# A second bank of sums in an attention pass, a split store in the prelude, and two moves, in an eight-layer graph network on one core

**Profiler page.** The page is one execution under the profiler, slowest core; times in us unless marked ns, Lnnn a source line. Parts: engine busy times, 40 slices in busy tenths (PEclk is TensorE's granted clock), DMA queues, the critical chain, the costliest instruction groups (busy, mean ns, idle before and its releaser), DMA issues. The chain is left out here.

```text
span 4930.8 us, 84285 instructions
## 1 busy us (share of the span) xinstructions
PE 3999.8 (81%) x19937; PEld 3088.3 (63%) x19938; DVE 2517.1 (51%) x6908; ACT 874.4 (18%) x2674; POOL 2941.7 (60%) x3001
## 2 busy tenths in 40 slices
PE   6887698877787896988599999986899998655569
PEld 3654376655554794765388888733677777555555
DVE  4433232225554226544356565468777777444444
ACT  2100000000000452000033333300122221222222
POOL 2777677767777443777654555263655564477750
PEclk8988799988877898999899999987999999777779
DMA  4333344434333225444322333165322232478740
GB/s 115 113 111 111 93 116 124 141 117 118 111 110 107 66 64 170 122 128 140 105 74 68 72 76 86 36 144 135 86 72 75 80 84 69 130 238 249 235 134 21
DMA packets 339633, 548.03 MB, mean 111 GB/s; under 512 B 87321, under 2 KB 244458, under 8 KB 339224
## 3 DMA queue, kind: packets, MB, share of 16 engines
q0 software_dynamic: 143584, 378.99, 27.7%
q1 hardware_dynamic: 152056, 132.58, 9.4%
q10 hardware_dynamic: 43840, 34.77, 2.4%
HBM read 450.52 MB, written 95.42 MB: 111 GB/s over the span
## 5 line engine op out<-in xcount | busy, mean ns | idle before, releaser
L1262 POOL DMA_INDIRECT rows<-table,src_c x1960 | 1862.9, 950 | 914.8 <-issue 607.6
L1454 PE MATMUL bank<-rows,sel 128*125 x3840 | 1181.0, 424 | 154.2 <-SPq L1274 99.4
L1454 PEld LDWEIGHTS bank<-rows,sel 128*125 128x125 f32 x3840 | 690.0, 205 | 357.6 <-issue 299.7
L1262 POOL DMA_INDIRECT rows<-attention_table,src_c x392 | 434.4, 1108 | 335.9 <-PE bank L1454 174.5
L1452 PEld LDWEIGHTS bank<-ident 128*125 128x125 f32 x1840 | 322.8, 192 | 289.5 <-SPq L1279 248.2
L2830 POOL DMA_INDIRECT rows<-table,src_c x392 | 370.6, 945 | 205.7 <-issue 112.1
L1452 PE MATMUL bank<-ident 128*125 128x125 f32 x1840 | 392.5, 296 | 121.8 <-SPq L1279 108.1
L1321 DVE SCALAR_TENSOR_TENSOR y<-bank,inv,y 125x256 f32 x244 | 117.8, 483 | 519.7 <-PE bank L1454 510.6
L1454 PE MATMUL bank<-rows,scratch 128*125 x1040 | 315.6, 419 | 72.9 <-SPq L1274 35.8
L2881 DVE TENSOR_TENSOR_SCAN weights_t<-scratch,weights_t,bank 128x512 f32<-128x512 bf16 x196 | 240.2, 1267 | 256.4 <-PE bank L2913 256.4
L1323 DVE TENSOR_TENSOR y<-bank,y 125x256 f32 (+1 forms) x366 | 155.7, 425 | 413.1 <-PE bank L1454 412.5
(11 more groups left out here) (518 smaller groups left out, 6476.3 us busy)
## 6 DMA issues: line engine op xcount, KB each, us to landing
scanned<-weights_t SPq DMA_DIRECT2D x98, 512.0 KB, 4.0
rows<-table,src_c POOLq DMA_INDIRECT x2352, 2.8
scratch<-src_rows SPq DMA_DIRECT2D x98, 256.0 KB, 4.0
scratch<-bars SPq DMA_DIRECT2D x98, 128.0 KB, 4.8
table<-stage ACTq DMA_DIRECT2D x107, 112.0 KB
weights_t<-in_L_ffn_W SPq DMA_DIRECT2D x16, 512.0 KB, 4.6
rows<-attention_table,src_c POOLq DMA_INDIRECT x392, 2.8
rows<-expert_outs SPq DMA_DIRECT2D x25, 224.0 KB
```

Of the source, the lines that this page charges most:

```text
L1262: pool.indirect_dma_start(out=m.rows[:, n * GW:n * GW + table.shape[1]], out_offset=None, in_=table, in_offset=bass.IndirectOffsetOnAxis(a ...
L1454: ins = nc.tensor.matmul(acc, m.sel[hot_row][:, s, :], rows, start=(s == 0), stop=(s == GT - 1))
```

**Starting point.**

| what | value |
|---|---|
| median of 3 runs | 4931.86 us (4927.04 to 4936.63) |
| profiled execution: time, span | 4932.61 us, 4930.8 us |
| mean granted clock of TensorE | 0.904 of full speed |
| busy: PE, PEld, DVE, ACT, POOL | 81%, 63%, 51%, 18%, 60% of the span |
| one middle period of the attention pass | 30.16 us (the copies at L2579 start at 3724.45 and 3754.61) |
| the periods of it that are alike | 22, from 3543 to 4177 us |

**Task.**

```python
x = x + _L2_gnn_ref(_layernorm(x), edge_index, W, att_src, att_dst, bias)   # softmax over a node's edges
x = x + _L2_ffn_ref(_layernorm(x)[None], router_w, router_b, W1, b1, W2, b2)[0]  # best expert of 32
```

**Patch.** Five edits. (1) The attention pass adds its sums into banks 0 and 5 in turn; a visit waits for the adding of the visit two before, except the first of a period, which waits for all before it. The passes with one or three banks keep their waits. (2) To free bank 5, the hidden units' expert numbers go to columns of bank 4; TensorE issues `choose` ahead of the first hidden part, ScalarE copies its result to `m.rt` in SBUF ahead of the first ReLU, and VectorE's masks read that copy. (3) The prelude stores from four buffers, each block by two DMAs. (4) The router pass ranks its second-last block behind the last block's entry and rows, as all others. (5) The zeroing of the sums in `sage_tiles` stands behind the first two tiles' copies.

```diff
-        self.xn, self.stage = [m.xn, m.xn2], [m.stage, m.h]
+        self.xn, self.stage = [m.xn, m.xn2], [m.stage, m.h, m.h2, m.xs2]
...
-        if t >= 2:
-            act.wait_ge(S(f"stored_{t % 2}"), 16 * (t // 2))
-        nc.scalar.copy(self.stage[t % 2][:, 0:D], self.table_bank[t % 2]).then_inc(S("staged"), 1)
+        if t >= 4:
+            act.wait_ge(S(f"stored_{t % 4}"), 32 * (t // 4))
+        nc.scalar.copy(self.stage[t % 4][:, 0:D], self.table_bank[t % 2]).then_inc(S("staged"), 1)
         act.wait_ge(S("staged"), t + 1)
-        act.dma_start(self.table[t * NB:(t + 1) * NB, :], self.stage[t % 2][:, 0:D]).then_inc(S(f"stored_{t % 2}"), 16)
+        by_parts(act, self.table[t * NB:(t + 1) * NB, :], self.stage[t % 4][:, 0:D], S(f"stored_{t % 4}"))
...
-            for odd in range(2):
-                sp.wait_ge(S(f"stored_{odd}"), 16 * ((BLOCKS + 1 - odd) // 2))
+            for n in range(4):
+                sp.wait_ge(S(f"stored_{n}"), 32 * ((BLOCKS + 3 - n) // 4))
...
+        after_alone = 2 % len(accs)
+        acc_of = lambda i: i % len(accs)
...
-                collect(v, d, 2)
+                collect(v, d, after_alone)
...
-                    before = 2 if len(accs) == 1 else 1 if i < 2 else 0
-                    sum_up(ready + i, groups[i], i % 3, i, i % 2, "onehot", "message", d * STEP + (i + 1), ready + (i + before))
+                    before = 2 if len(accs) == 1 or i < 3 - len(accs) else 1 if len(accs) == 2 or i < 2 else 0
+                    sum_up(ready + i, groups[i], acc_of(i), i, i % 2, "onehot", "message", d * STEP + (i + 1), ready + (i + before))
...
-        t, ending = d + 1, type(d) is int and d == BLOCKS - 2
-        if ending:
-            rank_dve(dve, S, d)
+        t = d + 1
         all_in()
         enter_dve(dve, S, t)
         add(0)
         normalize_dve(dve, S, t)
         add(1)
-        if not ending:
-            rank_dve(dve, S, d)
+        rank_dve(dve, S, d)
...
-            nc.vector.memset(m.y[:, :], 0.0).then_inc(S("emptied"), 1)
             turned(0)
             turned(1)
+            nc.vector.memset(m.y[:, :], 0.0).then_inc(S("emptied"), 1)
...
-    hidden_bank, chosen, hidden_numbers = [m.bank[1], m.bank[2]], m.bank[4][:, 0:NB], m.bank[5][:, 0:16]
+    hidden_bank, chosen, hidden_numbers = [m.bank[1], m.bank[2]], m.bank[4][:, 0:NB], m.bank[4][:, 256:272]
...
+        pe.wait_ge(S("constants"), 5)
...
-                dve.wait_ge(S("chosen"), d + 1)
+                dve.wait_ge(S("chosen_kept"), d + 1)
             dve.wait_ge(S("hidden"), d * 4 + b + 1)
...
-                ins = nc.vector.scalar_tensor_tensor(ht, chosen, of_hidden[:, q:q + 1], ht, ALU.is_equal, ALU.mult)
+                ins = nc.vector.scalar_tensor_tensor(ht, m.rt[:, :], of_hidden[:, q:q + 1], ht, ALU.is_equal, ALU.mult)
...
+        act.wait_ge(S("chosen"), d + 1)
+        nc.scalar.copy(m.rt[:, :], chosen).then_inc(S("chosen_kept"), 1)
         relu(0)
...
+        choose()
         hidden(0)
-        choose()
         visit(0)
...
-              primes=("stage", "norm_turned", "next_turned", "own_kept", "added"))
+              primes=("stage", "norm_turned", "next_turned", "own_kept", "added"), accs=[m.bank[0], m.bank[5]])
```

More of the change, by code:

```diff
@@ L1318, in collect @@
                 of_block = sums[:, bass.ds(d * YW, columns)]
-                acc = accs[k % len(accs)][0:NB, 0:columns]
+                acc = accs[k][0:NB, 0:columns]
                 if kind == "mean":
@@ L1362, in add @@
                     if beside:
-                        collect(ready + i, blocks[i], i % 3)
+                        collect(ready + i, blocks[i], acc_of(i))
                         prepare(d + 1, following, i)
@@ L1400, in _ @@
             for i in range(STEP):
-                collect(i, blocks[i], i % 3)
+                collect(i, blocks[i], acc_of(i))
                 if kind == "attention" and i + 2 < STEP:
@@ L1458, in alone @@
                 pe.sem_inc(S("turn_PE"), 1)
-                sum_up(v, found(pe, v)[0], 2, STEP, 0, "alone", "alone_message", v + 1, v + 2)
+                sum_up(v, found(pe, v)[0], after_alone, STEP, 0, "alone", "alone_message", v + 1, v + 2)
             registers = registers_of(pe)
@@ L1485, in _ @@
                 groups[i] = group_of(pe, opening, i, groups.get(i - 1))
-                sum_up(i, groups[i], i % 3, i, i % 2, "opened", "opened_message", i + 1, i + 2 if len(accs) == 1 else max(i, 1))
+                sum_up(i, groups[i], acc_of(i), i, i % 2, "opened", "opened_message", i + 1, i + 2 if len(accs) == 1 else max(i + 3 - len(accs), 1))
             read(pe, registers, 0)
@@ L1900, in pe_tile @@
     def pe_tile(pe, S, d, visit, ahead, close):
-        t, ending = d + 1, type(d) is int and d == BLOCKS - 2
+        t = d + 1
         visit(0)
         counts_pe(pe, S, d)
-        if ending:
-            places_pe(pe, S, d)
         visit(1)
@@ L1911, in pe_tile @@
         visit(3)
-        if not ending:
-            places_pe(pe, S, d, start=not close)
+        places_pe(pe, S, d, start=not close)
         visit(4)
```

**Effect.** The edit saved 0.6% of the run time.

The changed kernel takes 4899.66 us, median of 4 runs (4897.13 to 4905.86), against 4931.59 before (now 4 runs): a ratio of 0.994 with a 95% interval of 0.9928 to 0.9952, 31.9 us less. A time of 4896 and a range of 4885 to 4912 were forecast. The profiled run has a span of 4904.1 us (4905.86 us of time), so it lies 6.2 above the median, and its span is 26.7 shorter than that of before.

The account below looks back on a forecast made before the run. It took an attention period as VectorE's own work plus three waits, repeated 22 times. Attention 31, prelude 3.0 and router 2.2 sum to 36.2 off 4932.6, so 4896 us after a 0.75 median offset; range 4885 to 4912.

Parts of the forecast that it names:

- the cover of the choice: Attention period: choice issued first makes masks 0.31 late, covered by 0.08 as TensorE gains 0.39 against VectorE; taken as nil.
- the deviation: Attention pass: VectorE's wait for ScalarE's deviation, 1.10 a period, shrinks by 0.43, some 0.67 left.
- the rival that ends slower: Attention pass: gathers become the bound in all periods, at 31.0 each; 4946 us, chance 0.02.
- the attention term: Attention pass: two banks of sums cut VectorE's waits by 1.44 a period, 31.7 us over 22, of which 31 taken.
- the opening: Attention opening: visits gain at most 0.43 each for four; set against the last block, together nil.
- The fifth adding's wait: Attention period: VectorE's wait for the fifth visit's sums, 0.71 (15.6 us over 22), vanishes.
- The last block: Attention pass's end: no visits hide the choice's delay, so it pays 0.72; with the opening's gain taken as nil.
- Prelude: Prelude stores: steps may cost 0.6 more, 3.6 comes back before the next pass; together -3.0, between -3.6 and -2.3.
- Router: Router's end: the 2.27 ranking moves into VectorE's 2.32 wait for logits and just fits: -2.2.
- Zeroing: Expert tiles' start: the 5.56 memset behind the first two copies ends before the third tile needs it; nil.

Follow-up runs that it names:

- E2: Changed kernel with the choice again behind the first hidden part, no copy of it, masks reading the bank, two banks kept: 4897.33 us, period 28.85.
- E4: Changed kernel with choice behind, masks from the bank and the deviation ahead of the fourth ReLU, two banks kept: 4878.30 us, period 28.28.
- E3: Changed kernel with the next block's deviation on ScalarE ahead of the fourth ReLU instead of behind it: 4897.57 us, period 29.06.
- E6: Changed kernel with the attention opening's five visits waiting for all adding before them, as with one bank: 4904.29 us (one run), opening 43.62.
- E1: Kernel before with the choice issued first and copied to SBUF for the masks, still one bank of sums: 4945.44 us, period 30.94.
- E5: Changed kernel again, with only the visit number a gather waits for masked to seven bits on POOL: 4898.53 us, period 28.99.
- E11: Kernel before (one bank, choice behind, masks from the bank) with the deviation ahead of the fourth ReLU: 4897.33 us, period 28.97.
- E8: Kernel before with the prelude's stores in four buffers but one DMA of 125 rows a block: 4913.94 us in one run.

**Why the prediction was right, and where its sum was off.**

**Mechanism: right, but for the cover of the choice.** The second bank frees TensorE (1.31 a period by itself, E2); logits and fifth visit come without a wait; 0.62 remains for the deviation (forecast 0.67); gathers are no longer than before (before, then after):
```profile
L1262 POOL DMA_INDIRECT rows<-attention_table,src_c x392 | 434.4, 1108 | 335.9 <-PE bank L1454 174.5
```
```profile
L1264 POOL DMA_INDIRECT rows<-attention_table,src_c x392 | 432.0, 1102 | 315.1 <-PE bank L1456 161.6
```
1102 ns, against 1108 before, so the rival that ends slower falls by its own row. With masks from the bank (E2) the mean is 1097 where it is 1106 with masks from SBUF, and 1011 (E4) where it is 1015 (E3), all from 3550 to 4100 us: the masks' second SBUF source costs the gathers next to nothing. The Trainium skill (SBUF — State Buffer, section Who interferes with whom) has a VectorE instruction with two SBUF inputs contend with a GpSimd instruction that reads SBUF. For the masks these means do not show it.

**Size of the attention term: too large, 22 in place of 31.** The 23 periods up to the last gave 25.2 in place of 31; the opening (E6) and the last period took back the rest. The steps of the prediction that were off:
- Per period 1.16 in place of 1.41. The fifth adding's wait (0.71) was counted whole; 0.21 of idle time stays there when TensorE no longer makes VectorE wait. The view had booked it under the wait that ended last. That is 0.21 x 22 = 4.6. By rows, 0.48 for the deviation, 0.28 for the logits and 0.50 for the fifth adding make 1.26, against 1.31 in E2.
- The choice: "covered, by 0.08" failed. The hidden part comes 0.71 + 0.20 = 0.91 later against the copy of turned weights, not 0.72, and its ReLU 1.01 (2.80 behind the copy in place of 1.79); less the slack of 0.41 the first mask is 0.60 to 0.63 late, not 0.31, and a cover of 0.39 doesn't hold that. What shows of it is a wait 0.04 above the 0.15 that lay there before, and 0.02 a mask train: 0.12 a period, 2.6 in all (E2 got 0.14 back). With one bank, without cover, it is 0.78 (E1).
- The opening was to gain and lost 0.7 to 1.6 (E6).
- The last period, 34.90 and 36.35 in place of 33.70, stands in no term of the prediction. Two visits alone leave TensorE idle for 3 to 4 us each, and what runs behind them at the lower clock differs by run: the 32 products of the first two hidden parts took 3.84 after (granted clock 1.00) and 5.71 in E5 (0.64). With two banks the last period takes 30.67 to 36.35; what the change itself adds there can't be told.
- The last block paid 1.03 in place of 0.72, outside the 22, in the table's last stretch (4195.74 - 4183.64 = 12.10 from the copy of turned weights to the store's copy, 4221.56 - 4210.49 = 11.07 before).

**The picture behind it.** I took a period as VectorE's work plus its waits, and the gain as the waits taken away. For the bank that comes near (1.26 by rows, 1.31 measured), so most of the miss is not its fault. As a rule it fails: E2 to E4 show a period as the longest of several closed chains; in the changed kernel two were equal, so a wait could be moved about without gain. In the kernel before, the deviation's wait could be taken away at full price (E11), which the prediction did not see: the second bank was not needed for a gain of this size.

**The other terms.** Prelude -3.5 in place of -3.0: tail -3.3 (forecast -3.6), copies -0.2 (forecast +0.6), since most steps end up at ScalarE's 1.89 against 2.00 with waits. Router -2.0 (forecast -2.2). Zeroing nil.

**The total.** -22.2 - 3.5 - 2.0 = -27.7 by stretches. The medians say -31.9, with an interval from -23.7 to -35.5 that holds both. The profiled runs' four passes up to the attention pass vary from 3341.5 to 3351.1 over all 13 kernels, whichever way the router ends; so the profiles alone can't place a few us. That 4896 missed by only 3.7 us is partly luck: the parts fall 8.5 short of the 36.2 forecast, and 4 us that no stretch explains made up half of it. Where these come from stays open.

**What to carry to other kernels.**

Before a wait in a repeating period is priced, follow each closed chain through all engines that it crosses, and write its length: a period is no shorter than the longest of them, and an edit that shortens one of two equals gives next to nothing alone (2 us each, 21 together). Look first at short work that stands behind long work in an engine's order, as the deviation behind the ReLU: moving it was the cheapest edit here. When a loop waits for buffers, add buffers and see which engine binds next before a second issue for each block is put on it.

**What the runs showed of the hardware.**

A store of 125 rows of 1 KB in one DMA took 5.00 us from its last issue to the next pass's first (71.37 to 76.37, E8), as 112 + 13 rows in two 2.86 (81.17 to 84.03), though the two issues cost ScalarE 0.31 + 0.43 in place of 0.26. A gather's mean fell from 1106 ns (after, 3550 to 4100 us) to 1015 in E3, and from 1097 in E2 to 1011 in E4, where only ScalarE's order differs in each pair. The gathers may meet other operations of VectorE then; why was not tried.
